# Choosing the node column by scaled copies of the transposed masks in a graph attention edge loop

**Trace summary.** How to read it: one execution, slowest core, us unless ns; L and a number is a source line. 1 busy time by engine, 2 the same in 40 slices (tenths; PEclk the granted TensorE clock), 3 DMA queues, 4 the chain that set the end, 5 groups by cost and what they waited for, 6 DMA issues and landing times. The chain is left out here.

```text
span 2898.3 us, 56530 instructions
## 1 busy us (share of the span) xinstructions
PE 1655.7 (57%) x17359; PEld 1267.0 (44%) x17359; DVE 1538.2 (53%) x5813; ACT 687.3 (24%) x2082; POOL 1778.3 (61%) x1803
## 2 busy tenths in 40 slices
PE   6566664556566334443443366765666666557894
PEld 5334433434444223332332344554554454346783
DVE  5544445556666444544544555565564655453443
ACT  4222221112221112122122123224322233323220
POOL 1666666666666666666666665656566666645774
PEclk9666565655555555555555566777777667668997
DMA  9356555534454453365365467667656765547987
GB/s 297 109 163 166 163 159 152 174 96 124 122 155 116 118 127 104 96 181 149 107 175 152 135 179 220 177 187 210 195 161 198 219 205 147 158 125 218 250 235 207
DMA packets 317811, 480.53 MB, mean 166 GB/s; under 512 B 77671, under 2 KB 241593, under 8 KB 312893
## 3 DMA queue, kind: packets, MB, share of 16 engines
q0 software_dynamic: 90960, 237.28, 31.2%
q1 hardware_dynamic: 217420, 231.05, 25.9%
q10 hardware_dynamic: 9120, 8.49, 0.9%
HBM read 399.71 MB, written 110.47 MB: 176 GB/s over the span
## 5 line engine op out<-in xcount | busy, mean ns | idle before, releaser
L1264 POOL DMA_INDIRECT region<-node_table,src_idx x1612 | 1573.9, 976 | 926.4 <-remote 489.0
L1454 PE MATMUL ps_p<-region 128*32 128x65 f32 x12896 | 405.9, 293 | 779.6 <-DVE region L1702 614.0
L1454 PEld LDWEIGHTS ps_p<-region 128*32 128x32 f32 x12896 | 311.6, 153 | 884.6 <-DVE region L1702 690.5
L1710 DVE SCALAR_TENSOR_TENSOR acc<-ps_p,region,acc 128x65 f32 x806 | 192.9, 280 | 805.1 <-remote 750.4
L1330 ACT ACTIVATE ps_p<-region 128x16 f32<-128x16 f32 x403 | 75.5, 187 | 1033.7 <-DVE region L1696 553.3
L1326 ACT ACTIVATE region<-ps_s 128x128 f32<-128x128 f32 x403 | 111.3, 276 | 835.3 <-PE ps_s L1436 384.5
L1436 PE MATMUL ps_s<-ident,region 128*128 128x128 f32 x403 | 170.2, 422 | 215.2 <-DVE region L1696 120.7
L1702 DVE TENSOR_TENSOR region<-region,ps_p 128x512 f32<-128x512 f32 x403 | 273.3, 678 | 24.0 <-ACT ps_p L1330 11.9
L1440 PEld LDWEIGHTS ps_s<-region 128*128 128x128 f32 x806 | 215.5, 294 | 75.4 <-issue 49.9
L1436 PEld LDWEIGHTS ps_s<-ident,region 128*128 128x128 f32 x403 | 105.6, 262 | 238.2 <-DVE region L1696 132.8
L1440 PE MATMUL ps_s<-region 128*128 128x32 f32 x806 | 191.0, 327 | 6.7 <-issue 6.6
(11 more groups left out here) (371 smaller groups left out, 2663.0 us busy)
## 6 DMA issues: line engine op xcount, KB each, us to landing
region<-in_W_dram SPq DMA_DIRECT2D x84, 512.0 KB
expert_in<-run_rows SPq DMA_DIRECT2D x280, 130.0 KB
region<-node_table,src_idx POOLq DMA_INDIRECT x1612
acc<-in_W_dram SPq DMA_DIRECT2D x28, 512.0 KB
region<-expert_in SPq DMA_DIRECT2D x47, 260.0 KB
acc<-base_rows SPq DMA_DIRECT2D x13, 896.0 KB
qkv_rows<-region SPq DMA_DIRECT2D x49, 194.0 KB
y_rows<-acc SPq DMA_DIRECT2D x28, 256.0 KB
```

The costliest lines, as they stand in the source:

```text
L1264: pool.indirect_dma_start(out=rows[:, s, j, :], out_offset=None, in_=table[:, :], in_offset=bass.IndirectOffsetOnAxis(ap=src_idx[:, n * SU ...
L1454: m = pe.matmul(ps_p[s % 2][h * WIN:(h + 1) * WIN, 0:HC], wts[:, s % 2, j, h, :], rows[:, s, j, h * HC:(h + 1) * HC], start=j == 0, stop=j ...
L1710: m = dve.scalar_tensor_tensor(out=a, in0=ps_p[s % 2][:, 0:HC], scalar=here[:, k, at(n)], in1=a, op0=ALU.mult, op1=ALU.add)
```

**Starting point.**

| | before |
|---|---|
| time, median of 3 runs (without the profiler) | 2545.5 us (2535.86 to 2548.71) |
| span of the profiled execution | 2898.3 us |
| the profiled execution's own time | not recorded apart from its span |
| TensorE matmul busy | 1655.7 us (57%) |
| TensorE weight load busy | 1267.0 us (44%) |
| VectorE busy | 1538.2 us (53%) |
| ScalarE busy | 687.3 us (24%) |
| GpSimd busy | 1778.3 us (61%) |
| mean DMA rate | 166 GB/s |
| mean granted TensorE clock | 0.643 |

**Task.**

```python
h = jnp.einsum('nd,hdf->nhf', x, W)
a_src = jnp.einsum('nhf,hf->nh', h, att_src)
a_dst = jnp.einsum('nhf,hf->nh', h, att_dst)
e = jax.nn.leaky_relu(a_src[src] + a_dst[dst], NEG_SLOPE)   # slope 0.2
ex = jnp.exp(e - emax[dst])
denom = jax.ops.segment_sum(ex, dst, num_segments=N)
msg = h[src] * (ex / denom[dst])[:, :, None]
out = jax.ops.segment_sum(msg, dst, num_segments=N)
```

**Patch.** The choice between a block's two node columns moves from VectorE to the product. VectorE no longer blends the two columns of destination logits ahead of the product. ScalarE copies the transposed mask twice, scaled by each of the two 0/1 vectors, and TensorE makes two accumulating products with the two columns. The slope of the leaky relu moves into the tables: the table row holds the source logits and 0.2 times them, the node columns hold d - m and 0.2 d - m, so that the logit is one addition over 8 columns and one maximum of the halves. A table row grows from 264 to 268 elements. On VectorE, body n becomes the logits of n, the preparation of n+3, the weighting of n, and the additions of n-1. The 16 products of a block stay.

```diff
@@ -882,16 +882,14 @@
     rows = carve(SL, SUB, ROW)
     mask = carve(ML, SUB, WIN)
-    maskT = carve(2, P)
-    dsel = carve(ML, SUB, 8)
+    maskT = carve(2, 2, P)
+    dsel = carve(ML, 2, SUB, 8)
     wts = carve(2, SUB * G_HEADS, WIN).rearrange("p s (j h) w -> p s j h w", h=G_HEADS)
     over_rows = used[0]
     rel = carve((BLOCKS + 1) * SUB)
     lg = carve(2, SUB, G_HEADS)
     ex = carve(2, SUB, G_HEADS)
-    z = carve(SUB, G_HEADS)
-    lr = carve(SUB, G_HEADS)
-    t8 = carve(2, 8)
+    z = carve(SUB, 2 * G_HEADS)
     idx = carve(SL * SUB, dt=I32)
@@ -1323,7 +1321,9 @@
 
                 act.wait_ge(maskT_ps, n + 1)
-                act.activation(maskT[:, s % 2, :], ps_s[s % 2][:, 0:P], ACT.Copy).then_inc(maskT_ready, 1)
+                for k in range(2):
+                    m = act.activation(maskT[:, s % 2, k, :], ps_s[s % 2][:, 0:P], ACT.Copy, scale=here[:, k, at(n)])
+                m.then_inc(maskT_ready, 1)
 
@@ -1437,8 +1437,10 @@
             def node_logits(n, s):
                 pe.wait_ge(maskT_ready, n + 1)
-                pe.matmul(ps_s[s % 2][:, 2 * P:2 * P + SUB * 8], maskT[:, s % 2, :],
-                          dsel[:, n % ML].rearrange("p j c -> p (j c)"), start=True, stop=True).then_inc(dlog_ps, 1)
+                for k in range(2):
+                    m = pe.matmul(ps_s[s % 2][:, 2 * P:2 * P + SUB * 8], maskT[:, s % 2, k, :],
+                                  dsel[:, n % ML, k].rearrange("p j c -> p (j c)"), start=k == 0, stop=k == 1)
+                m.then_inc(dlog_ps, 1)
 
@@ -1607,17 +1609,19 @@
             for i in range(2):
                 logit_weights(i)
+            own.do(dve.tensor_scalar(w_h[:, :, DIM + 4:DIM + 8], w_h[:, :, DIM:DIM + 4], SLOPE, None, ALU.mult))
             dve.sem_inc(weights, 1)
             unit_scales(0)
             dve.wait_ge(w_mean, 1)
-            centre(w_h, ps_p[0][:, 0:DIM + 8])
+            centre(w_h, ps_p[0][:, 0:DIM + 12])
             dve.sem_inc(weights, 1)
             for i in range(1, 3):
                 group_stats(i)
 
             def node_logit(i):
                 dve.wait_ge(h_ready, (i + 1) * XG)
-                own.do(dve.tensor_copy(sd3[:, i * XG:(i + 1) * XG, :], hrow[:, i % 2, :, G_HEADS * HC:]))
+                own.step(dve.tensor_copy(sd3[:, i * XG:(i + 1) * XG, 0:4], hrow[:, i % 2, :, G_HEADS * HC:G_HEADS * HC + 4]))
+                own.do(dve.tensor_copy(sd3[:, i * XG:(i + 1) * XG, 4:8], hrow[:, i % 2, :, ROW:]))
                 dve.sem_inc(sd_ready, 1)
@@ -1641,7 +1645,6 @@
             own.do(dve.scalar_tensor_tensor(out=sm(4), in0=sm(3), scalar=SLOPE, in1=sm(3), op0=ALU.mult, op1=ALU.max))
             dr = drow.rearrange("p (t c) -> p t c", c=8)
-            own.step(dve.tensor_copy(dr[:, :, 0:4], d_))
             own.step(dve.tensor_copy(spread.rearrange("p (c j w) -> p c j w", c=SUB, j=SUB),
@@ -1658,7 +1661,8 @@
             own.do(dve.scalar_tensor_tensor(out=sm(2), in0=sm(1), scalar=SLOPE, in1=sm(1), op0=ALU.mult, op1=ALU.max))
             own.do(dve.scalar_tensor_tensor(out=sm(5), in0=sm(4), scalar=GUARD, in1=sm(2), op0=ALU.add, op1=ALU.min))
-            own.do(dve.tensor_copy(dr[:, :, 4:8], sm(5)))
+            own.step(dve.tensor_tensor(dr[:, :, 0:4], d_, sm(5), ALU.subtract))
+            own.do(dve.scalar_tensor_tensor(out=dr[:, :, 4:8], in0=d_, scalar=SLOPE, in1=sm(5), op0=ALU.mult, op1=ALU.subtract))
             dve.sem_inc(drow_ready, 1)
@@ -1677,23 +1681,19 @@
                 dve.wait_ge(table_out[i], 16 * XG * ((X_GROUPS + 1 - i) // 2))
 
-            def prepare(n, s):
+            def prepare(n):
+                own.step(dve.tensor_tensor(mask[:, n % ML], bcast(rel[:, bass.ds(n * SUB, SUB)], 2, WIN), bcast(win, 1, SUB),
+                                           ALU.is_equal))
                 c = dve.value_load(column[0:1, at(n)], min_val=0, max_val=ACC_C - 2)
-                own.do(dve.tensor_scalar(t8[:, 0, :], drep[:, bass.ds(c, 1), :].squeeze(1), here[:, 0, at(n)], None, ALU.mult))
-                own.do(dve.scalar_tensor_tensor(out=t8[:, 1, :], in0=drep[:, bass.ds(c + 1, 1), :].squeeze(1),
-                                                scalar=here[:, 1, at(n)], in1=t8[:, 0, :], op0=ALU.mult, op1=ALU.add))
-                own.step(dve.tensor_tensor(dsel[:, n % ML], bm, bcast(t8[:, 1, :], 1, SUB), ALU.mult))
-                own.do(dve.tensor_tensor(mask[:, n % ML], bcast(rel[:, bass.ds(n * SUB, SUB)], 2, WIN), bcast(win, 1, SUB),
-                                         ALU.is_equal))
+                own.do(dve.tensor_tensor(dsel[:, n % ML], bcast(bm, 1, 2), bcast(drep[:, bass.ds(c, 2), :], 2, SUB), ALU.mult))
                 dve.sem_inc(mask_ready, 1)
 
             def logits(n, s):
                 dve.wait_ge(gathered[s], slot_count(n, s, 64, SL))
                 dve.wait_ge(dlog_ps, n + 1)
                 d8 = ps_s[s % 2][:, 2 * P:2 * P + SUB * 8].rearrange("p (j c) -> p j c", c=8)
-                own.do(dve.tensor_tensor(z, rows[:, s, :, G_HEADS * HC:ROW], d8[:, :, 0:4], ALU.add))
-                own.do(dve.scalar_tensor_tensor(out=lr, in0=z, scalar=SLOPE, in1=z, op0=ALU.mult, op1=ALU.max))
-                dve.tensor_tensor(lg[:, s % 2], lr, d8[:, :, 4:8], ALU.subtract).then_inc(logits_ready, 1)
+                own.do(dve.tensor_tensor(z, rows[:, s, :, G_HEADS * HC:ROW], d8, ALU.add))
+                dve.tensor_tensor(lg[:, s % 2], z[:, :, 0:4], z[:, :, 4:8], ALU.max).then_inc(logits_ready, 1)
 
@@ -1714,14 +1714,15 @@
 
             def body(n, s, ahead=3):
+                more = ahead == 3 or n + 3 < BLOCKS
                 logits(n, s)
-                if not isinstance(n, int) or n >= 1:
+                if more:
+                    prepare(n + 3)
+                weigh(n, s)
+                if n >= 1:
                     accumulate(n - 1, (s + SL - 1) % SL)
-                weigh(n, s)
-                if ahead == 3 or n + 3 < BLOCKS:
-                    prepare(n + 3, s + 3)
             for n in range(3):
-                prepare(n, n)
+                prepare(n)
             dve.wait_ge(mix_loads, 16 * MIX_LOADS)
```

More of the change, by code:

```diff
@@ L31 @@
 HC = F_HEAD + 1
-ROW = G_HEADS * HC + G_HEADS
+ROW = G_HEADS * HC + 2 * G_HEADS
 SLOPE = 0.2
@@ L41 @@
 ACC_C = N_PAD // WIN + 1
-REGION = 15300
+REGION = 15600
 WINDOWS = -(-N_NODES // WIN)
@@ L970, in main_stage @@
     hrow = under(2 * XG, ROW + G_HEADS).rearrange("p (s j) c -> p s j c", s=2)
-    w_h = under(KC, DIM + 8)
+    w_h = under(KC, DIM + 12)
     TURNED_X = XN * KC * XG * P
@@ L1301, in table_rows @@
                                scale=rstd[:, n:n + 1])
-                act.activation(hrow[:, i % 2, j, G_HEADS * HC:], ps_x[n % 4][:, DIM:DIM + 8], ACT.Copy,
+                act.activation(hrow[:, i % 2, j, G_HEADS * HC:], ps_x[n % 4][:, DIM:DIM + 12], ACT.Copy,
                                scale=rstd[:, n:n + 1]).then_inc(h_ready, 1)
@@ L1408, in _ @@
             pe.wait_ge(weights, 1)
-            column_sums(ps_p[0][:, 0:DIM + 8], w_h)
+            column_sums(ps_p[0][:, 0:DIM + 12], w_h)
             pe.wait_ge(weights, 2)
@@ L1417, in _ @@
                 for c in range(KC):
-                    m = pe.matmul(ps_x[n % 4][:, 0:DIM + 8], xT_group[:, i % XN, c, j * P:(j + 1) * P], w_h[:, c, :],
+                    m = pe.matmul(ps_x[n % 4][:, 0:DIM + 12], xT_group[:, i % XN, c, j * P:(j + 1) * P], w_h[:, c, :],
                                   start=c == 0, stop=c == KC - 1)
@@ L1593, in logit_weights @@
                     own.do(dve.tensor_tensor(tmp, w_h[:, c, 0:DIM], att[:, i, :], ALU.mult))
-                    own.do(dve.tensor_reduce(w_h[:, c, DIM + 4 * i:DIM + 4 * i + 4],
+                    own.do(dve.tensor_reduce(w_h[:, c, DIM + 8 * i:DIM + 8 * i + 4],
                                              tmp.rearrange("p (h f) -> p h f", f=F_HEAD), AX.X, ALU.add))
@@ L1958, in any_order_stage @@
     table = g["table"]
-    acc3, src_idx, idx, dst_raw, rel, rows, mask, maskT, dsel, wts, lg, ex, z, lr, win = (e[k] for k in (
-        "acc3", "src_idx", "idx", "dst_raw", "rel", "rows", "mask", "maskT", "dsel", "wts", "lg", "ex", "z", "lr", "win"))
+    acc3, src_idx, idx, dst_raw, rel, rows, mask, maskT, dsel, wts, lg, ex, z, win = (e[k] for k in (
+        "acc3", "src_idx", "idx", "dst_raw", "rel", "rows", "mask", "maskT", "dsel", "wts", "lg", "ex", "z", "win"))
     with ExitStack() as ctx:
@@ L2048, in body @@
                 act.wait_ge(mask_ps, m + (BLOCKS + 1))
-                act.activation(maskT[:, 0, :], ps_s[:, 0:P], ACT.Copy).then_inc(mask_back, 1)
+                act.activation(maskT[:, 0, 0, :], ps_s[:, 0:P], ACT.Copy).then_inc(mask_back, 1)
                 act.wait_ge(lg_ready, m + (BLOCKS + 1))
@@ L2070, in body @@
                 pe.wait_ge(mask_back, m + (BLOCKS + 1))
-                pe.matmul(ps_s[:, 2 * P:2 * P + SUB * 8], maskT[:, 0, :], dsel[:, 0].rearrange("p j c -> p (j c)"),
```

(10 more changed lines are left out.)

**Outcome.** Faster: a run takes 1.6% less time than it did.

The changed kernel took 2505.7 us (2499.16 to 2508.31, 4 runs) against 2547.11 us before (2535.86 to 2549.61, 4 runs): ratio 0.9843, 95% interval 0.9819 to 0.9867. It is faster by 41.4 us, or 0.10 us for each of the 403 blocks, where 0.6 us a block had been forecast.

What follows compares the result with a forecast made beforehand. The prediction took a ring between VectorE and TensorE to bound the edge loop. 1.13 - 0.52 gave 0.6 us a block, 242 us over 403 blocks, scaled to 212 and cut to about 150: 2395 us, range 2280 to 2510.

Steps and rivals of the forecast that it cites:

- a ring: In the edge loop, VectorE and TensorE waiting for each other were claimed to set the period, 6.00 us a block.
- Weighting ahead of the additions: On VectorE, weighting block n before adding block n-1's products was to remove TensorE's 1.13 us wait per block.
- VectorE's saved operations: One of three logit operations and two of about 0.23 us each, claimed worth little once VectorE is off the ring.
- The second node product: On TensorE's queue, one more product per block was to cost 0.52 us.
- The second mask copy: On ScalarE, copying the mask twice was to add 0.28 us, done a block ahead and hidden.
- GpSimd is the next bound: In the edge loop, GpSimd's 4.85 us a block was to stop the gain after up to 1.2 us.
- the step from 212 to 150 us: Cut in the whole kernel's forecast gain, for GpSimd's bound perhaps being nearer without the profiler and blocks waiting on other work.
- The sum, 0.6 us over 403 blocks: Net edge-loop gain, 1.13 - 0.52 us a block: 242 us of the profiled span, scaled to 212, cut to about 150.
- The way to the other side: In the edge loop, 4.87 us stays, second product and copy run in series: 0.3 us a block added, about 2650 us; slower 0.09.

**Why the prediction was wrong.**

The main cause of the measured outcome: GpSimd's row gathers set the period of the edge loop before and after the change, 0.95 us busy (the median) plus 0.30 us of issue each, four to a block, 5.0 us; with one gather of four left out, the kernel fell from 2550.1 to 2411.5 us before the change and from 2505.7 to 2250.0 us after it (one run each). What the change gains is only a part of the time that GpSimd had waited for a free slot, 65.3 us before and 36.9 us after. Of these 28.4 us, 22.2 us lie between 1300 and 2100 us (15.9 us of them after 1700 us), where VectorE also works for the experts. VectorE's two blending operations, 0.25 and 0.23 us a block, made that part. Put back alone, with nothing reading their result, they raised the kernel (with VectorE's old order, which makes no difference there) from 2502.0 to 2545.6 us, which is the time before the change (ratio 0.9993, 0.9974 to 1.0013).

- **The edge loop is bound by a ring (VectorE and TensorE waiting for each other in turn) of 6.00 us, of which 4.87 us pass from the products' start to their release: wrong, and the step that carried the rest.** It was read from one profiled execution of 2898.3 us beside times of 2545.5 us, and the prediction scaled it by 0.88 where it should have asked what was different in it. In that trace the mask copy came 2.28 us after the recorded end of the transposition that it waits for; in a second profiled execution of the same kernel, span 2538.4 us, it came 0.04 us after. There the additions wait for no products. The unchanged kernel made 931 gathers between 300 and 1500 us, the first trace 789.
- **Weighting ahead of the additions takes 1.13 us a block off the ring: wrong.** That order alone made the kernel slower, 2564.8 against 2543.1 us (ratio 1.0075, 1.0056 to 1.0094). The preparation, with its operations and a 0.58 us gap while the column's number is read, moved between logits and weights, and the products started 2.58 us after the logits instead of 1.81 us. With the old order in the changed kernel it took 2502.0 us, no more than with the new one (2505.7 us).
- **VectorE's saved operations are worth little: wrong.** The two blending operations alone are all of the gain that can be measured.
- **The second node product costs 0.52 us a block on TensorE's queue: the size about holds, the cost does not show.** Both products together were 205.7 us over 233 blocks between 300 and 1500 us, 0.44 us each. TensorE had idle time for it: in the changed kernel it waited 327.4 us for weights between 300 and 2100 us. With both products, both copies and the blend in place the kernel took the time of before, but it also had one logit operation less, so only the sum of these is shown to be nothing.
- **The second mask copy, 0.28 us, is hidden: not wholly.** The two copies take 0.62 us where one took 0.28 us. With both copies, both products and the blend VectorE's weighting waited 58.8 us for ScalarE's exp between 300 and 2100 us, against 33.3 us before the change. That kernel was no slower than before, with one logit operation saved; what the copy alone costs was not tried.
- **GpSimd is the next bound, at 4.85 us a block, with up to 1.2 us to win before it: right engine, wrong room.** 4.85 us was made of busy and "issue" time alone, but a gather that waits for a remote event has its 0.30 us of issue inside that wait. Gathers follow each other at 1.26 us, 5.0 us a block. The unchanged kernel stood about there already: in the execution of 2540.5 us it made a block in 5.16 us. The prediction allowed 62 us for this, the step from 212 to 150 us, which was too little by far.
- **The sum, 0.6 us over 403 blocks, scaled and cut to 150 us**: measured 41.4 us, 0.10 us a block. The measured time lies within the range, near its upper end, and the direction was right, both by luck: the mechanism was another.
- **The way to the other side** (a second product and a second copy in series) didn't occur. Its sum does not follow from its terms either: 0.52 and 0.28 us make 0.80 us a block, and 0.3 us was added.

Two places of the Trainium skill bear on this. Perfetto Trace Analysis, section "Summary: the profiler window per engine type", says that the interval shown for a DMA issued by GpSimd ends when the last descriptor is written, and leaves the movement of the data out. The trace agrees: in the changed kernel VectorE started a block's logits at 1205.07, after 2.11 us of waiting for gathered rows, though the span shown for the last of the block's gathers was 1202.21 to 1203.17. Such waits make 338.8 us in all. VectorE: DVE Perf Modes, section "The TRN2 errata", says that a VectorE operation with its source in SBUF pays a fixed extra latency whatever its size. The trace fits this: the second blending operation, of 8 elements a partition, took 228 ns, and the one that builds the mask, of 128 elements, 284 ns. They are different operations, so the fixed part isn't separated.

**What to carry to other kernels.**

Before reading a ring from a trace, compare its span with the timed runs; where they differ clearly (here by 14%), take a second trace, or don't price a wait that the timed runs may not have. When one engine issues back to back at a fixed pace (here 1.26 us a gather), the gain of everything else inside that loop is at most what that engine now waits, 65 us here, and not what the others' operations add up to. A reordering that takes work behind a wait also puts other work ahead of it: count what then stands between the last input and the operation that frees the buffer.

**What the runs showed of the hardware that was not expected.**

- One and the same kernel had a profiled execution of 2898.3 us and another of 2538.4 us. In the first, VectorE, ScalarE and GpSimd all saw TensorE's signals late, and at the same moment (within 0.15 us of each other in the quiet stretch). The cause is open.
- VectorE has 0.58 to 0.68 us idle ahead of an operation whose address is a number that it has just read from memory, when no earlier operation is still running to cover it: 279.1 us over the loop ahead of the additions in the unchanged kernel, 58.0 us in the changed one, where the weighting covers it, and 164.3 us ahead of the choice of the columns instead. Ahead of the first blending operation it is 15.0 us where the weighting runs before it, and 247.5 us where the logits do.
